# A graph layer and routed experts on one core: tile groups with deeper rings, and the traffic spread over other queues

**Profiler page.** One profiled execution on the slowest core, in us unless ns is written; L12 is line 12 of the kernel. 1 busy time (PEld: TensorE's weight loads), 2 busy tenths in 40 slices (PEclk: granted clock), 3 DMA queues, 4 the chain that ended last, 5 costly groups with the idle time before them and its releaser, 6 DMA issues.

```text
span 1429.3 us, 12520 instructions
## 1 busy us (share of the span) xinstructions
PE 1128.6 (79%) x3254; PEld 554.6 (39%) x3254; DVE 814.2 (57%) x1214; ACT 690.0 (48%) x3152; POOL 144.1 (10%) x186
## 2 busy tenths in 40 slices
PE   0232468799989999999999968999999866676790
PEld 0010223334434444444444434555545533443460
DVE  4678766888889898989979024434363101100042
ACT  7889886888678875865767001111112211111130
POOL 0000000000000000000000150000057100000075
PEclk9965788999999999999999988999999966656795
DMA  9999998999989999878776495888885433333414
GB/s 385 398 395 396 404 369 328 367 378 387 376 318 365 354 351 343 300 288 321 293 275 261 151 379 192 274 274 277 272 281 169 153 114 115 100 105 114 139 51 141
DMA packets 83047, 391.36 MB, mean 274 GB/s; under 512 B 9288, under 2 KB 40224, under 8 KB 66592
## 3 DMA queue, kind: packets, MB, share of 16 engines
q1 hardware_dynamic: 74688, 368.38, 69.9%
q0 software_dynamic: 7936, 22.08, 4.5%
q10 hardware_dynamic: 352, 0.10, 0.0%
HBM read 372.70 MB, written 17.83 MB: 273 GB/s over the span
## 4 chain that ended last, share of the span: by engine, by line
PE 55%; DMA 16%; DVE 12%; POOL 5%; SPq 4%; ACT 4%; issue 3%; DVEq 0%; POOLq 0%; ACTq 0%
PE bank L844 44%; DMA raw<-in_adj 11%; DVE turned L648 4%; DMA raw<-y_rows 4%; ACT discard L524 3%; POOL raw L487 3%; DVE part L673 3%; PE bank L943 2%; PE bank L932 2%; SPq L374 2%; SPq L375 2%; DVE g L648 1%; PE bank L923 1%; DMA xs<-in_x 1%; POOL y_rows L464 1%
## 5 line engine op out<-in xcount | busy, mean ns | idle before, releaser
L844 PE MATMUL bank<-turned,g 128*128 128x512 f32 x1644 | 773.2, 619 | 30.4 <-DVE turned L648 29.6
L524 ACT ACTIVATE discard<-raw 128x256 bf16<-128x256 f32 x1408 | 562.9, 402 | 61.1 <-DMA raw<-in_adj 60.4
L844 PEld LDWEIGHTS bank<-turned,g 128*128 128x128 f32 x1644 | 315.6, 197 | 400.6 <-issue 354.0
L648 DVE STREAM_TRANSPOSE turned<-raw 128x1024 f32<-128x1024 f32 x259 | 303.0, 1212 | 4.5 <-PE bank L844 4.5
L524 ACT ACTIVATION_READ_ACCUMULATOR discard<-raw 128x1 f32 x1408 | 263.8, 187 | 0.0
L673 DVE TENSOR_REDUCE part<-raw 128x5 f32<-128x1280 f32 x128 | 187.0, 1465 | 80.3 <-DMA raw<-in_adj 80.2
L776 DVE COPY raw<-bank 128x512 f32<-128x512 f32 x20 | 13.8, 691 | 208.4 <-PE bank L943 208.4
L844 PE MATMUL bank<-g 128*128 128x512 f32 x180 | 91.3, 635 | 29.9 <-DVE g L648 25.2
L426 POOL DMA_DIRECT2D xs<-in_x x32 | 17.5, 547 | 905.6 <-DVE g L655 727.9
L844 PE MATMUL bank<-prod,g 128*128 128x512 f32 x224 | 106.5, 603 | 2.7 <-DVE prod L648 2.7
L572 ACT ACTIVATE raw<-bank 128x512 f32<-128x512 f32 x20 | 11.9, 597 | 161.0 <-PE bank L923 161.0
(11 more groups left out here) (124 smaller groups left out, 684.1 us busy)
## 6 DMA issues: line engine op xcount, KB each, us to landing
raw<-in_adj SPq DMA_DIRECT2D x128, 2048.0 KB, 9.1
turned<-in_adj_t SPq DMA_DIRECT2D x152, 512.0 KB, 4.4
xs<-in_x POOLq DMA_DIRECT2D x32, 256.0 KB, 5.6
raw<-in_pack SPq DMA_DIRECT2D x80, 80.5 KB, 1.9
y_rows<-raw POOLq DMA_DIRECT2D x20, 256.0 KB, 11.5
raw<-y_rows SPq DMA_DIRECT2D x20, 256.0 KB, 3.2
z_rows<-raw SPq DMA_DIRECT2D x20, 256.0 KB, 3.4
out<-prod SPq DMA_DIRECT2D x12, 256.0 KB, 3.0
```

The lines of the kernel that those rows point to most:

```text
L524: nc.scalar.activation(discard[:, k % 2, :], raw[:, n % RAW, i, :], ACT.Copy, accum_out=part[:, s % 2, i, 2 * q + h:2 * q + h + 1])\
L648: nc.vector.transpose(dst, src[:, :, :, p[1] % TQ, :]).then_inc(piece_turned, 1)
L844: ins = nc.tensor.matmul(bank[:, :], g[:, t, HB * h + b, :], slot(p)[:, b, :], start=(b == 0 and p in opens), stop=(b == HB - 1 and p in c ...
```

**Old kernel.**

| What | Value |
|---|---|
| Median of 3 runs (lowest, highest) | 1425.74 us (1424.77, 1426.66) |
| The profiled execution's own time / its span | 1431.08 us / 1429.3 us |
| PE, DVE, ACT, POOL busy over the span | 79%, 57%, 48%, 10% |
| Granted TensorE clock, mean | 0.889 |
| First group's expert matmul starts; last group's ends | 1126.34 us; 1353.26 us |
| Four matmuls of one piece: at 1032 us / at 1157 us | 1.72 us / 3.73 us |
| SyncE issues four weight tiles (from 1157.97 us) | 3.66 us |
| First scatter to `y_rows` to last (48, mean 1047 ns busy) | about 61 us |
| First gather starts; last gather's landing starts and takes | 1357.16 us; 1418.39 us and 2.54 us |
| TensorE busy in 1354 to 1370, 1370 to 1390, 1390 to 1410, 1410 to 1429 us | 14.93, 19.13, 6.59, 0.00 us |
| DMA share, 900 to 1000 us (pieces alone, PE 100% busy) / 1370 to 1390 us (gathers) | 0.84 / 0.20 |

**Computes.**

```python
# x (8192, 128), adj (8192, 8192), W (128, 128), 32 experts, hidden size 32; all f32
def gnn(H, A, W):
    d = jnp.sum(A, axis=1) ** (-0.5)
    return jax.nn.relu((d[:, None] * A * d[None, :]) @ H @ W)

def ffn(x):
    idx = jnp.argmax(x @ router_w.T + router_b, axis=-1)
    h = jax.nn.relu(jnp.einsum('nd,ndh->nh', x, W1[idx]) + b1[idx])
    return jax.nn.relu(jnp.einsum('nh,nhd->nd', h, W2[idx]) + b2[idx])

x = x + gnn(layernorm(x), adj, W)
x = x + ffn(layernorm(x))
```

**Change tried.** The groups' rings are deeper: four tiles of rows, four results and seven groups of weights (28 tiles) instead of two, two and three; rows, results and turned rows now lie in the buffers of the already scattered strips. ScalarE's queue loads the rows, GpSimd stores the results, and SyncE loads weights with one combined register load for each group, the first seven groups of weights before the groups start. VectorE instead of ScalarE copies the turned rows out of PSUM. Two groups are done to a piece, beginning at step 121 and ending at step 131. The zeroing of `y_rows` is put in fours between the loads of `x`. The last adds stand between quarters of the last strip's experts.

```diff
@@ -120,32 +120,35 @@
         step(at + 5, "route", n)
         step(at + 7, "rank", n)
     step(at + 7, "place")
-    at += 14
+    PLACED = at + 7
+    at += 12
     for n in range(NR, STRIPS - 2):
         at = max(ready[n], at)
         step(at, "message", n)
         step(at + 4, "flip", n)
         step(at + 5, "route", n)
-        step(at + 8, "choose", n)
+        step(at + 7, "choose", n)
         for c in range(QUARTERS):
-            step(at + 9, "experts", n, c)
-        step(at + 10, "emit", n)
-        at += 11
+            step(at + 8, "experts", n, c)
+        step(at + 9, "emit", n)
+        at += 9
     FIRST_GROUP = at + 1
     for k in range(GROUPS + 2):
-        step(min(end, FIRST_GROUP + k), "group", k)
+        step(min(end - 1, FIRST_GROUP + k // 2), "group", k)
     m, n = STRIPS - 2, STRIPS - 1
-    at = max(ready[m], at + 2)
-    assert at + 8 < end
+    at = max(ready[m], FIRST_GROUP + GROUPS // 2 + 1)
+    assert at + 7 < end
     step(at, "message", m)
     step(at + 4, "flip", m)
     step(at + 5, "route", m)
-    step(at + 8, "choose", m)
+    step(at + 7, "choose", m)
     steps_at.setdefault(end, []).extend([
         ("experts", m, 0), ("message", n), ("experts", m, 1), ("flip", n), ("experts", m, 2),
         ("route", n), ("experts", m, 3), ("choose", n), ("emit", m)])
-    steps_at[end] += [("experts", n, c) for c in range(QUARTERS)]
-    steps_at[end] += [("add", k) for k in range(4)] + [("emit", n)] + [("add", k) for k in range(4, NR)]
+    adds = {0: range(0, 4), 1: range(4, 7), 3: range(7, 9)}
+    for c in range(QUARTERS):
+        steps_at[end] += [("experts", n, c)] + [("add", k) for k in adds.get(c, ())]
+    steps_at[end] += [("emit", n)] + [("add", k) for k in range(9, NR)]
     TAIL = end + 1
 
     x_v = x.rearrange("(s p b) f -> s p b f", s=STRIPS, b=B)
@@ -240,14 +243,15 @@
             return raw_flat[:, cut[0] - size:cut[0]]
 
         y_all = [room(B * D) for _ in range(NR)]
-        WEIGHTS = 3 * TG
+        hid_r = [room(TG * P) for _ in range(2)]
+        RING = 7
+        WEIGHTS = RING * TG
+        weights_at = cut[0]
         weights = [room(PACKED + 3)[:, 0:PACKED] for _ in range(WEIGHTS)]
-        tiles_at = cut[0]
-        y_tile = [room(TG * D) for _ in range(2)]
-        y_tile_t = [room(TG * P) for _ in range(2)]
-        hid_r = [room(TG * P) for _ in range(2)]
-        res = [room(TG * D) for _ in range(2)]
-        scratch = raw_flat[:, tiles_at:cut[0]]
+
+        TILE_RING, RES_RING = 4, 4
+        y_tile, res, y_tile_t = y_all[0:TILE_RING], y_all[TILE_RING:TILE_RING + RES_RING], y_all[8:10]
+        scratch = raw_flat[:, weights_at:cut[0]]
         cut2 = [SLOTS2 * HB * ROWS]
         turned_flat = turned[:, :, :, :].rearrange("p k b r -> p (k b r)")
 
@@ -327,15 +331,15 @@
         f_placed = sem("f_placed")
         f_tile_experts = sem("f_tile_experts")
         rows_sorted = sem("rows_sorted")
-        weights_in = [sem(f"weights_in{i}") for i in range(3)]
-        tile_in = [sem(f"tile_in{i}") for i in range(2)]
+        weights_in = [sem(f"weights_in{i}") for i in range(RING)]
+        tile_in = [sem(f"tile_in{i}") for i in range(TILE_RING)]
         r_turned = sem("r_turned")
         r_t = sem("r_t")
         r_z = sem("r_z")
         r_hid = sem("r_hid")
         r_o = sem("r_o")
         r_res = sem("r_res")
-        res_out = [sem(f"res_out{i}") for i in range(2)]
+        res_out = [sem(f"res_out{i}") for i in range(RES_RING)]
         rows_back = [sem(f"rows_back{n}") for n in range(NR)]
         f_added = sem("f_added")
         stored_r = sem("stored_r")
@@ -364,39 +368,35 @@
                     sp.wait_ge(piece_used, slot_free[p])
                 sp.dma_start(slot(p), adj_t[s, t, h]).then_inc(piece_in[slot_of[p][1]], 16)
 
-            def load_group(k):
+            def load_weights(k):
 
                 if k == 0:
                     sp.wait_ge(f_tile_experts, 1)
-                if k >= 3:
-                    sp.wait_ge(r_o, k - 2)
-                for j in range(TG):
-                    e = sp.value_load(tile_expert[0:1, TG * k + j:TG * k + j + 1], min_val=0, max_val=E - 1)
+                if k >= RING:
+                    sp.wait_ge(r_o, k - RING + 1)
+                _, experts_of = nc.values_load_multi_w_load_instructions(
+                    tile_expert[0:1, TG * k:TG * k + TG], engines=[mybir.EngineType.SP], min_val=0, max_val=E - 1)
+                for j, e in enumerate(experts_of):
                     sp.dma_start(weights[(TG * k + j) % WEIGHTS],
-                                 pack[bass.ds(e, 1)].rearrange("o p f -> (o p) f")).then_inc(weights_in[k % 3], 16)
-                if k == 0:
-                    sp.wait_ge(rows_sorted, 16 * BLOCKS)
-                if k >= 2:
-                    sp.wait_ge(r_turned, k - 1)
-                sp.dma_start(y_tile[k % 2].rearrange("p (k f) -> p k f", k=TG), y_rows_v[k])\
-                    .then_inc(tile_in[k % 2], 16)
-
-            def store_group(k):
-                sp.wait_ge(r_res, k + 1)
-                sp.dma_start(z_rows_v[k], res[k % 2].rearrange("p (k f) -> p k f", k=TG))\
-                    .then_inc(res_out[k % 2], 16)
-
-            def group_traffic(j):
-                if 0 <= j < GROUPS:
-                    load_group(j)
-                if 0 <= j - 3 < GROUPS:
-                    store_group(j - 3)
-
+                                 pack[bass.ds(e, 1)].rearrange("o p f -> (o p) f")).then_inc(weights_in[k % RING], 16)
+
+            def load_first_tiles():
+                sp.wait_ge(rows_sorted, 16 * BLOCKS)
+                for k in range(TILE_RING):
+                    sp.dma_start(y_tile[k].rearrange("p (k f) -> p k f", k=TG), y_rows_v[k]).then_inc(tile_in[k], 16)
+
+
+            AHEAD = 6
+            loads_at = {}
+            for k in range(GROUPS):
+                at = PLACED + 10 + 2 * k if k < RING else FIRST_GROUP + AHEAD + (k - RING + 2) // 2
+                loads_at.setdefault(min(at, end), []).append(k)
             for i, p in enumerate(phase2):
                 load_piece(p)
-                group_traffic(i - FIRST_GROUP - 3)
-            for j in range(end - FIRST_GROUP - 2, GROUPS + 3):
-                group_traffic(j)
+                if i == FIRST_GROUP + AHEAD:
+                    load_first_tiles()
+                for k in loads_at.get(i, []):
+                    load_weights(k)
             for n in range(NR):
                 sp.wait_ge(f_added, n + 1)
                 sp.dma_start(out_v[ffn[n]], prod[:, ffn[n], :].rearrange("p (b f) -> p b f", b=B)).then_inc(stored_r, 16)
@@ -444,6 +444,7 @@
                           allow_small_or_imprecise_dtypes=True).then_inc(experts_set, 1)
             pool.wait_ge(experts_set, 3 + EC)
             pool.tensor_copy(number, which[0:E, 0:P]).then_inc(experts_set, 1)
+            load_x(STRIPS + 1, ffn[1])
             zeros = y_all[NR - 1]
             pool.wait_ge(raw_by_act, ACT_GROUPS * len(chunks1))
             pool.memset(zeros, 0.0).then_inc(sort_set, 1)
@@ -460,10 +461,10 @@
                                pattern=[[1, P]], channel_multiplier=-1).then_inc(sort_set, 1)
             pool.affine_select(out=upto, in_=upto, compare_op=ALU.is_ge, fill=0.0, base=0,
                                pattern=[[1, E], [-1, E]], channel_multiplier=0).then_inc(sort_set, 1)
-            for k in range(GROUPS):
-                pool.dma_start(y_rows_v[k], zeros.rearrange("p (k f) -> p k f", k=TG)).then_inc(zeroed, 16)
-            for n in range(NR + 1):
+            for n in range(1, NR + 1):
                 load_x(STRIPS + n + 1, ffn[n + 1])
+                for k in range(4 * (n - 1), min(GROUPS, 4 * n)):
+                    pool.dma_start(y_rows_v[k], zeros.rearrange("p (k f) -> p k f", k=TG)).then_inc(zeroed, 16)
             pool.wait_ge(zeroed, 16 * GROUPS)
             pool.wait_ge(f_placed, 1)
             for j in range(BLOCKS):
@@ -477,11 +478,15 @@
                 pool.wait_ge(f_res, n - NR + 1)
                 pool.dma_start(out_v[ffn[n]], x1[:, n % 2, :, :]).then_inc(stored[n % 2], 16)
 
+            load_x(STRIPS + NR + 3, ffn[NR + 3])
             for n in range(NR, STRIPS - 2):
                 store(n)
-            load_x(STRIPS + NR + 3, ffn[NR + 3])
-            for i in range(2):
-                pool.wait_ge(res_out[i], 16 * len(range(i, GROUPS, 2)))
+            for k in range(GROUPS):
+                pool.wait_ge(r_res, k + 1)
+                pool.dma_start(z_rows_v[k], res[k % RES_RING].rearrange("p (k f) -> p k f", k=TG))\
+                    .then_inc(res_out[k % RES_RING], 16)
+            for i in range(RES_RING):
+                pool.wait_ge(res_out[i], 16 * len(range(i, GROUPS, RES_RING)))
             for j in range(BLOCKS):
                 n, b = j // B, j % B
                 pool.indirect_dma_start(out=y_all[n][:, D * b:D * b + D], out_offset=None, in_=z_rows,
@@ -565,11 +570,6 @@
```

(27 more changed lines are left out.)

**Outcome.** New time over old: 0.8804, so faster.

The kernel takes 1256.29 us (median of 4 runs, 1254.04 to 1257.84), against 1426.2 us before on the same chip. The ratio is 0.8804, with a 95% interval of 0.8783 to 0.8826. This is outside the range of 1270 to 1342 us, on the fast side.

A forecast was written before the change was run, and what follows sets the result against it. The old loop was taken as bound by a two-deep ring behind one queue, the new by SyncE or TensorE. Groups from 1107 to 1202, pieces to 1245, experts to 1287, end 10, less 3, gave 1294; stalls made it 1300 us, range 1270 to 1342.

The forecast's parts named there:

- a shallow ring behind one queue: Group loop before the change: a two-deep ring behind SyncE's queue was said to bind it, 12.73 us for a group.
- a piece at the slow clock: Group loop before the change: counted at 3.73 us among the parts of a group's 12.73 us.
- the length of the loop: Group loop after the change: 11 steps of 8.6 us, 95 us, where 22 steps took 228 us.
- stalls at full rings: Added at the end of the sum: some stalls make 1294 us into 1300 us.
- the start of the groups: Before the loop: groups start near 1107 us instead of 1124 us.
- 15.6 us of TensorE's idle time: Before the groups: TensorE stood still while zeroing filled the DMA engines; 10 us of it counted back.
- four pieces less before the groups: Before the loop: fewer pieces let the groups start 7 us earlier.
- what follows the groups: From the groups' end at 1202 us: pieces and a message to 1245, last experts to 1287, then about 10 us.
- 20 pieces and a message: Behind the groups: pieces at 2.0 us each, since gathers share the DMA engines, and one message, to 1245 us.
- the last experts: After the pieces and message: 42 us as before, to 1287 us.
- 3 us off: Whole sum: 3 us subtracted because the profiled span exceeds the median, giving 1294 us.
- The gathers: After the groups: 61 us, beside pieces and experts from 1206 to 1270 us, no longer setting the end.

**Why the forecast had the direction and not the size.**

**The main cause of the gain** is that a row load no longer stands behind weight tiles in an in-order queue. Before, the last matmul of a group released a weight buffer, SyncE then issued four weight tiles (4.4 us with the first register load) and only behind them the row load (3.3 us), and the group's matmuls (5.0 us at the low clock) came last: 12.7 us for a group (12.5 on the mean from the fourth on), with TensorE 72.9 us idle in 229.7 us and its clock granted at 0.67. After the change TensorE is idle for 1.8 us there and the 20 groups take 72.9 us. Putting the row load ahead of the weights, with nothing else changed, took the kernel from 1425 to 1335 us; issuing the row loads from ScalarE, with nothing else changed, took it to 1316 us, 109 of the 170 us of the whole change (1426 to 1256 us).

**Where a page and the runs differ.** The Trainium skill, page "DMA: Bandwidth & Descriptors", section "Issuing engines are not separate DMA queues", says that initiating DMAs on several engines only saves the sequencer's time to initiate them, "which is usually small relative to the DMA itself". Here it saved more than the time of issue: the 18 row loads that moved to ScalarE's queue had taken SyncE 0.43 us each, 8 us by this estimate, and moving them gave 109 us. The four weight tiles and their wait had stood before each of them, and the reordering on one and the same queue gave 90 us, which is no saving of issue at all. The Trainium skill, page "DMA: Bandwidth & Descriptors", section "Anatomy of one DMA — SWDGE (gpsimd) path", adds that DMA engines do not wait on semaphores and that any such wait happens on the issuing sequencer before dispatch. The section tells the path of GpSimd's transfers, and the traces here agree for SyncE's: its wait for a weight buffer also held a row load whose own buffer was free.

**Right in the main:** the forecast that a shallow ring behind one queue bound the loop, not TensorE or the DMA engines. In the groups' stretch the granted clock went from 0.67 to 1.00. Two things in it were read loosely. The ring that closed the cycle was not the rows' (two deep) but the weights' (three deep). And the forecast counted a piece at the slow clock (3.7 us) among the parts of the 12.7 us; with it the parts would make 15.7 us, and halving the number of pieces in the old loop left the kernel at 1428.6 us. Against the full change, the two halves of the remedy weigh about the same: with all rings as shallow as before but the queues split the kernel took 1275.7 us, 19 us more; with deep rings on one queue, and the rows ahead of the weights, 1280.3 us, 24 us more. Either is nearly enough, and deep rings with nothing else changed in the old kernel were not run.

**Wrong, the length of the loop (95 us forecast, 72.9 measured).** This is the step that failed most. It took SyncE to be the bound, at about 8 us for two groups and a piece, made that 8.6 us, and counted eleven such steps. SyncE's rate is just that: pairs of weight groups go out at 1109.74, 1117.47 and so on to 1159.30 us, 8.26 us apart. The timeline of SyncE's queue in the kernel after (start us, us of issue, count last):

```profile
1109.74 5.38 SPq L380 DMA_DIRECT2D raw<-in_pack  x8
...
1117.47 5.74 SPq L380 DMA_DIRECT2D raw<-in_pack  x8
...
1159.30 1.88 SPq L380 DMA_DIRECT2D raw<-in_pack  x4
```

But 7 of the 20 groups of weights were loaded before the loop, so SyncE had only 13 to issue and finished at 1161.2 us, with the last expert matmuls at 1173.6 us. It waited for no buffer once it had begun at 1109.7 us, so the 8.26 us are its own, and TensorE never waited for weights. A queue slower than its consumer (8.26 against 7.1 us) does not bind while the lead lasts, and here the lead was longer than the loop. The forecast named the prefetch and left it out of the sum. The 6 us that it added at the end for stalls at full rings did not come either: TensorE was idle for 1.8 us in the stretch.

**Wrong, the start of the groups (1107 forecast, 1100.7 measured).** The forecast put 15.6 us of TensorE's idle time in one 20 us window down to the zeroing, which filled the DMA engines, and counted 10 us of them back. With the zeroing's burst put back the kernel took 22 us more, and TensorE waited 17.4 us again. The DMA engines are as full without the burst (share 0.94 to 1.02), and TensorE does not wait. What had cost the time was the load of `x` standing behind 5 MB of stores: in the burst kernel it was issued 18 us later (839.2 us instead of 821.3) and took 15.7 us to land instead of 7.1. The bytes in themselves cost nothing. It is the same fault as in the loop, on another queue. That 22 us is more than the 17.4 us of waiting; in the two profiled executions the difference is 19.0 us, and the rest lies in the scatter of the runs. The 1.6 us between 17.4 and 19.0 fit the first piece behind the wait: its four matmuls took 3.6 us at a granted clock of 0.50, against 1.9 us at 1.00 without the burst. The other term, 7 us for four pieces less before the groups, was too large: with the burst put back the groups started at 1119.7 us, only 3.9 us earlier than before.

**Wrong, what follows the groups (95 us forecast, 80.3 measured).** The forecast had 43 us for 20 pieces and a message, 42 us for the last experts and 10 us for the end. Measured were 37.2 us (1173.5 to 1210.7), 34.6 us (to 1245.3) and 8.6 us. The pieces were taken at 2.0 us for fear of the gathers' traffic and ran at about 1.8 us. The experts' 42 us were to be "as before", and 42.6 us is what TensorE needed before from 1354 us to its last matmul at 1396.6 us; but five pieces (8.85 us from 1353.18 us) still preceded the experts there, which themselves took 34.6 us, as they do after. That was a misreading of where one stage ends.

**Also wrong, in small:** the forecast took 3 us off, because the profiled span before exceeded the median. It did so only because that execution took longer than the others (1431.08 us against a median of 1426.2 us). An execution takes 1.7 us more than its span (1255.64 us against 1253.9 us), so the sign was the other. Together the three stretches (6, 22 and 15 us too long) and the 6 us for stalls, less this, are the 44 us between 1300 and 1256.

**The gathers, forecast rightly.** They left the end of the critical path: they now start at 1178.4 us and end beside the experts. The stretch behind the groups did not shrink for it (76.0 us before, 80.3 after). Before, 48 gathers, one every 1.27 us, filled it while TensorE finished early; now 20 pieces, where there were five, and the experts fill it. So fifteen more pieces, some 27 us of TensorE's time, cost 4.3 us there. And by itself moving pieces behind the groups did nothing: with only the denser schedule the old kernel took 1428.6 us against 1426.5, since its pieces had run in the time when SyncE issued weights.

The parts are not a sum. Put into the kernel before, the order of the queue alone gives 90 us and the rows' own queue alone 109 us; taken out of the kernel after, the spread zeroing costs 22, the depth 19 and the split of the queues 24 us. The shorter schedule steps, the combined register load and the copy moved to VectorE were not run by themselves, and their share within the rest stays open.

**What to carry to other kernels.**

When a load is waited for, look first at what stands before it in its queue and what that waits for: a wait written for one buffer holds everything behind it. Moving the urgent load ahead, or to a queue of its own, is a change of a few lines: here it gave 90 or 109 us with no ring deeper. It should be tried before a deeper ring is built. When costing a prefetched stream, compare the lead with the length of the stage: a supplier that is slower than its consumer costs nothing until its lead is used up (here 8.26 us against 7.1 us for two groups, with 7 of 20 groups loaded ahead). And read the end of one stage and the start of the next from instructions, not from busy sums of windows.

**What the runs showed of the hardware.**

- DMA traffic at a share of 0.94 to 1.02 did not delay TensorE from 820 to 860 us when the loads of `x` stood ahead of the zeroing stores; with the stores issued first in one burst, the share was 0.73 from 840 to 860 us and TensorE stood idle for 17.4 us in that time. A 256 KB load of `x` issued behind the burst of twenty stores landed after 15.7 us, against 5.4 to 7.1 us for the four loads issued from 821 to 857 us with the stores put in fours between them.
- Behind those 17.4 us of idle time four matmuls of 128 x 512 took 3.6 us at a granted clock of 0.50; from 863 to 867 us the clock was 1.00 again.
- 256 KB row loads landed after 4.1 us (median) in a stretch with a DMA share of 0.87, against 3.2 us in one with 0.38; the weight tiles of the whole kernel after 3.4 us against 1.9 us.
- SyncE issued four weight tiles, with a register load between each two, in 3.6 to 4.0 us; with one combined register load for each four, eight tiles took 5.4 to 6.5 us. In the new loop the issuing of small weight tiles took most of SyncE's 8.26 us cycle.
